# Batching the product of probabilities and V: sixteen pieces in four bursts instead of fourteen places

## The chip, the cores and the metric

One NeuronCore of one Trainium2 chip. The metric is the device time of one execution in microseconds (us), median of several runs. The profile is of one execution.

## The reference

Two graph attention layers over 16 graphs of 512 nodes with 256 features, all in float32. Layer 0 has one head whose scores are a sum of two node terms; layer 1 has 8 heads of 32.

```python
x = _layernorm(x + _L0_gnn_ref(x, adj, W_fc, W_attn), axis=-1)
x = _layernorm(x + _L1_gnn_ref(x, adj, Wq, Wk, Wv, Wg, bg), axis=-1)
# in layer 1, per graph and head:
scores = jnp.where(mask, q @ k.T / sqrt(32), -inf)
attn = softmax(scores)            # 512 x 512
c = attn @ v                      # 512 x 32: the product of this change
gate = sigmoid(concat([c, x]) @ Wg.T + bg)
y = gate * x + (1 - gate) * c
```

## The kernel before

The attention of layer 1 is cut into 32 units per graph, one for each of 8 heads and 4 tiles of 128 query rows. `unit(u)` numbers them so that a quarter of eight units holds four heads and two of the query tiles; quarters 0 and 1 are the first four heads, 2 and 3 the last four.

Every engine has its own program with the same outer shape: a function `step(b, ...)` for graph b that runs over `u` from 0 to 31, and a fixed table (`PE_...`, `DVE_...`, `ACT_...`) that says at which u each other job is put. These tables are the order of each engine's queue; nothing is reordered when it runs. Step b works on three graphs: the attention of graph b (`attend`), the whole of layer 0 and the projections of graph b+1 (`pre`), and the gate, residual and norm of graph b-1 (`post`). The steps -1 to 2 and 13 to 17 are written out, the steps 3 to 12 are a loop that does two of them per turn.

The life of one unit: TensorE multiplies q and k into the PSUM bank `ps_s[u % 2]` (`scores`, L356). VectorE adds the mask, scales and takes the minimum (L632). ScalarE exponentiates and sums into `probs[u % 2]` (L773). TensorE transposes the four 128x128 blocks into `ps_t[u % 2]` (`turn`, L372), two slots after the scores. ScalarE copies them to `probs_t` (L752), or VectorE (L586) for the six units in `BY_VECTOR`, one slot later. The scores of unit u wait for the exponential of unit u-2, the transposes of unit u for the copy of unit u-2.

Once all eight units of a quarter are copied, `attend_v` (L389) multiplies them with v. The product of a quarter is summed over four tiles of 128 keys, `kt` 0 to 3: these are the sixteen pieces of a graph. One piece is four small products, one for each head, that write four different groups of 32 partitions of `ps_c`; a float32 product shows as two matrix instructions, so a piece is 8 of them, 128x32 weights against 128x256. `PE_V` says at which u each piece stands (32 and more means the next step). At a given u TensorE issues the scores of unit u, then the pieces put there, then the transposes of unit u-2, then whatever else the tables put there. The first piece of a quarter waits for the copies of its last unit, the last one signals `c_mm`; `normalise` (L608, at u = 23 and at u = 7 of the next step) waits for that, and so does the copy of a quarter's probabilities into the buffer that the quarter but one before used.

Other jobs of TensorE near the pieces: the v projections at u = 4 to 7 and the query/key projections at 26 to 29 (both L405), transposes of z at 8 to 11 (L462), the products of layer 0 at 11 to 14 and 16 to 19 (L477), the gate at 16, 17, 19 and 21 (L405), transposes for the row sums at 5 and 22 (L398), of x at 23 (L514) and of y at 30 and 31 (L546). VectorE has among others the statistics of y at 30 and 31 (L735, L739), the masks of layer 0 at 1 to 4 (L641), the staging of queries and keys at 27 to 30 (L729) and the copies of v at 9 and 10 (L671); ScalarE has z exponentials at 5, 6, 8, 9 (L792), z copies at 9 to 12 (L799) and the tanh of the gate at 18 and 21 (L817).

Of the kernel before, what the change touches and what calls it, by code (L numbers as in the profile page):

```python
# [39 lines left out]
def two_layer_gat(nc, x, adj, w_fc, w_attn, wq_t, wk_t, wv_t, wg_t, bg, eye, out):  # L40
# [17 lines left out]

    PE_V = (11, 12, 13, 15, 20, 21, 21, 22, 27, 28, 30, 31, 36, 37, 37, 38)
    PE_ROWS1 = 5
    PE_PROJ_V = (4, 5, 6, 7)
    PE_TURN_Z = (8, 9, 10, 11)
# [56 lines left out]
    with ExitStack() as ctx:  # L121
# [219 lines left out]
        def _(pe):  # L341
# [34 lines left out]
            def attend_v(b, qq, kt):  # L376

                half, qh = qq // 2, qq % 2
                if kt == 0:
                    u = qq * Q + Q - 1  # L380
                    pe.wait_ge(p_vector, NV * b + vector_copies(u))
                    pe.wait_ge(p_scalar, (U - NV) * b + scalar_copies(u))
                    if qq == 0:
                        pe.wait_ge(v_done, 2 * b + 2)
                    if qh == 0:
                        wait(pe, c_done, 2 * b + half)
                for j in range(HPH):
                    h = half * HPH + j
                    last = mm(ps_c[j * DK:j * DK + DK, qh * 2 * P:qh * 2 * P + 2 * P], v[:, kt, h * DK:h * DK + DK],  # L389
                              probs_t[:, qq % 2, j, kt], start=(kt == 0), stop=(kt == NT - 1))  # L390
                if kt == NT - 1:
                    last.then_inc(c_mm, 1)
# [15 lines left out]
            def step(b, attend, pre, post, late, ahead, parity=None):  # L408
# [3 lines left out]
                for u in range(U):  # L412
                    if attend:
                        scores(b, u)
                    for n in range(4 * NT):
                        if u == PE_V[n] and attend:
                            attend_v(b, n // NT, n % NT)
                        if u == PE_V[n] - U and post:
                            attend_v(q, n // NT, n % NT)
# [519 lines left out]
```

## Time and profile before

| | |
|---|---|
| time, median of 3 runs | 1129.53 us (1126.66 to 1130.24) |
| span of the profiled execution | 1125.8 us |
| TensorE (PE) busy | 90% |
| TensorE weight loads (PEld) busy | 62% |
| VectorE (DVE) busy | 73% |
| ScalarE (ACT) busy | 73% |
| GpSimd (POOL) busy | 24% |
| mean granted TensorE clock | 0.978 |
| chain that ended last | PE 60%, issue 11%, ACT 10%, DVE 9% |

No time of its own is given for the profiled execution beside its span; the span is 3.7 us below the median and 0.9 us below the fastest run, and what lies around it is thus a few us. Busy shares are means over the whole span and say nothing about which engine sets the pace in one part of it. Matrix instructions are pipelined and their ends are modelled, so prices are read from start to start. In a timeline a bracket such as `[0.75 <-PE ps_s L356]` means that the engine had been idle for 0.75 us and that this wait ended with that instruction of the other engine.

### The profile page before, as it was taken

To read this page: it belongs to the slowest core of one execution; us is meant where nothing else is said; L and a number is where in the kernel's file an instruction comes from. 1 tells how busy PE (TensorE), PEld (TensorE's weight loads), DVE (VectorE), ACT (ScalarE), POOL (GpSimd) and SP (SyncE) were. 2 spreads that over 40 slices of the span, in tenths; PEclk is the share of its full clock that TensorE was granted. 3 is DMA by queue.
4 is the path that set the end of the run, shared out by engine and by line. 5 is a ranking of instruction groups with operands and counts; after the bars stand their busy time and mean duration, and the time that the engine had idled before them with its cause. 6 is when DMAs were issued, how large, how long until landed. Compare 5 with 4: busy or idle time off the path is not lost.

```text
span 1125.8 us, 23985 instructions
## 1 busy us (share of the span) xinstructions
PE 1012.5 (90%) x6916; PEld 700.8 (62%) x6916; DVE 824.3 (73%) x2316; ACT 818.9 (73%) x1953; POOL 272.4 (24%) x307
## 2 busy tenths in 40 slices
PE   4589999999999899998999899998999999999994
PEld 3465666666666666665666566665666666666552
DVE  6487878687787767867686777867778786877761
ACT  2277778787787677777777677876878777787772
POOL 1202223131223213132131322313132221311103
PEclk9799999999999999999999999999999999999997
DMA  4261607044260713517053260714408062340601
GB/s 162 52 155 35 173 2 211 15 111 116 46 180 2 191 37 77 150 24 203 2 148 78 61 167 2 196 30 99 130 10 216 1 177 50 70 100 4 166 1 38
DMA packets 64092, 103.79 MB, mean 92 GB/s; under 512 B 9264, under 2 KB 27088, under 8 KB 63952
## 3 DMA queue, kind: packets, MB, share of 16 engines
q1 hardware_dynamic: 63952, 102.11, 35.7%
q8 instruction: 65, 1.06, 0.4%
q14 instruction: 75, 0.61, 0.2%
HBM read 26.58 MB, written 8.39 MB: 31 GB/s over the span
## 4 chain that ended last, share of the span: by engine, by line
PE 60%; issue 11%; ACT 10%; DVE 9%; POOL 1%; DVEq 1%; ACTq 0%; POOLq 0%
PE misc L405 17%; PE ps_t L372 15%; PE ps_c L389 10%; PE misc L477 9%; PE ps_s L356 7%; ACT probs L773 4%; DVE ps_s L632 3%; ACT z L792 2%; ACT probs_t L752 2%; PE misc L462 1%; DVE z L641 1%; ACT x_t L826 1%; PE misc L546 1%; DVE s_min L632 1%; ACT recip_b L758 1%
## 5 line engine op out<-in xcount | busy, mean ns | idle before, releaser
L632 DVE CUSTOM_DVE_ANT_0 ps_s<-ps_s,mask_add 128x512 f32<-128x512 f32 x512 | 355.6, 696 | 228.5 <-PE ps_s L356 221.6
L773 ACT ACTIVATE probs<-ps_s,s_min 128x512 f32<-128x512 f32 x512 | 354.0, 691 | 212.8 <-DVE s_min L632 135.1
L372 PE MATMUL ps_t<-ident,probs 128*128 128x128 f32 x2048 | 330.4, 285 | 16.7 <-ACT probs_t L752 16.4
L372 PEld LDWEIGHTS ps_t<-ident,probs 128*128 128x128 f32 x2048 | 232.9, 142 | 158.6 <-issue 92.1
L356 PE MATMUL ps_s<-qk_pack 128*128 128x512 f32 x512 | 256.4, 501 | 33.9 <-ACT probs L773 17.3
L752 ACT COPY probs_t<-ps_t 128x512 f32<-128x512 f32 x416 | 244.9, 589 | 9.3 <-issue 9.1
L389 PE MATMUL ps_c<-probs_t,v 128*32 128x256 f32 x2048 | 157.5, 391 | 1.5 <-ACT probs_t L752 0.8
L356 PEld LDWEIGHTS ps_s<-qk_pack 128*128 128x128 f32 x512 | 98.5, 192 | 71.0 <-ACT probs L773 32.6
L477 PE MATMUL misc<-x_in,z_t 128*128 128x256 f32 x512 | 131.7, 382 | 0.0
L773 ACT ACTIVATION_READ_ACCUMULATOR probs<-ps_s,s_min 128x1 f32 x512 | 101.7, 199 | 0.0
L477 PEld LDWEIGHTS misc<-x_in,z_t 128*128 128x128 f32 x512 | 88.8, 192 | 7.3
L389 PEld LDWEIGHTS ps_c<-probs_t,v 128*32 128x32 f32 x2048 | 44.3, 108 | 78.2 <-issue 69.2
L405 PE MATMUL misc<-x_hi,w_hi 128*128 128x512 f32 x192 | 87.3, 455 | 2.4 <-DVE x_lo L717 2.3
L405 PE MATMUL misc<-x_lo,w_hi 128*128 128x512 f32 x192 | 76.2, 397 | 0.0
L405 PE MATMUL misc<-x_hi,w_lo 128*128 128x512 f32 x192 | 75.6, 394 | 0.0
L870 POOL TENSOR_SCALAR z<-z,f 128x512 f32<-128x512 f32 x64 | 48.3, 756 | 101.1 <-DVE z_max L641 101.1
L632 DVE DVE_READ_ACCUMULATOR2_ANT s_min<- 128x1 f32 x512 | 72.2, 141 | 0.0
L586 DVE COPY probs_t<-ps_t 128x512 f32<-128x512 f32 x96 | 65.8, 686 | 6.8 <-PE ps_t L372 6.8
L881 POOL TENSOR_SCALAR neg_mean<-mean_var 128x2 f32<-128x2 f32 x16 | 3.1, 191 | 276.4 <-DVE mean_var L702 276.4
L462 PE MATMUL misc<-ident,z 128*128 128x128 f32 x256 | 41.6, 288 | 29.3 <-DVE v L671 17.1
L844 POOL TENSOR_SCALAR var_eps<-mean_var 128x2 f32<-128x2 f32 (+1 forms) x48 | 9.3, 194 | 236.0 <-DVE mean_var L739 134.4
L857 POOL TENSOR_SCALAR mask_add<-adj_in 128x1024 bf16<-128x1024 int32 x15 | 55.3, 3690 | 40.6 <-DVE s_min L632 40.5
(76 smaller groups left out, 1445.7 us busy)
## 6 DMA issues: line engine op xcount, KB each, us to landing
qk_pack<-stage SPq DMA_DIRECT2D x512, 128.0 KB, 2.6
adj_in<-adj SPq DMA_DIRECT2D x16, 1024.0 KB, 6.9
x_in<-x SPq DMA_DIRECT2D x16, 512.0 KB, 3.7
out<-y_out SPq DMA_DIRECT2D x16, 512.0 KB, 3.8
probs_t<-wq_t SPq DMA_DIRECT2D x1, 256.0 KB, 6.9
probs_t<-wk_t SPq DMA_DIRECT2D x1, 256.0 KB, 7.1
probs_t<-wv_t SPq DMA_DIRECT2D x1, 256.0 KB, 7.4
probs_t<-wg_t SPq DMA_DIRECT2D x1, 256.0 KB, 7.5
```

Source lines behind the costliest of these rows:

```text
L356: mm(ps_s[u % 2][:], qk_pack[:, h, 0, qt * P:qt * P + P], qk_pack[:, h, 1], start=True, stop=True).then_inc(s_mm, 1)
L372: last = nc.tensor.transpose(ps_t[u % 2][:, kt * P:kt * P + P], probs[:, u % 2, kt * P:kt * P + P], ident[:])
L389: last = mm(ps_c[j * DK:j * DK + DK, qh * 2 * P:qh * 2 * P + 2 * P], v[:, kt, h * DK:h * DK + DK], probs_t[:, qq % 2, j, kt], start=(kt == ...
L405: last = mm(dst, a, c, start=start and n == 0, stop=stop and n == len(pairs) - 1)
L462: last = nc.tensor.transpose(bank[:, mt * P:mt * P + P], z[:, t, mt * P:mt * P + P], ident[:])
L477: last = mm(bank[:, t % 2 * H:t % 2 * H + H], z_t[:, mt, t * P:t * P + P], x_in[:, nxt, mt], start=(mt == 0), stop=(mt == NT - 1))
L586: vec.tensor_copy(probs_t[:, qq % 2, j, :, r * P:r * P + P], ps_t[u % 2][:].rearrange("p (k q) -> p k q", k=NT)).then_inc(p_vector, 1)
L632: vec.tensor_tensor_reduce(ps_s[u % 2][:], ps_s[u % 2][:], mask_add[:, par, qt], -SCALE, BIG, ALU.add, ALU.min, s_min[:, u:u + 1]).then_in ...
L752: nc.scalar.copy(probs_t[:, qq % 2, j, :, r * P:r * P + P], ps_t[u % 2][:].rearrange("p (k q) -> p k q", k=NT)).then_inc(p_scalar, 1)
L773: fun(probs[:, u % 2], ps_s[u % 2][:], ACT.Exp, bias=s_min[:, u:u + 1], scale=-1.0, accum_out=s_sum[:, h, qt:qt + 1]).then_inc(s_exp, 1)
L857: gp.tensor_scalar(mask_add[:, par, 0:2], adj_in[:, 0:2], 0.0, MASKED, ALU.is_equal, ALU.mult).then_inc(mask_a, 1)
L870: gp.tensor_scalar(z[:, t], z[:, t], f12[:, nxt, 0, t:t + 1], 1.0, ALU.add, ALU.mult).then_inc(z_added, 1)
```

## The change

The sixteen places in `PE_V` become four, each holding the four pieces of one quarter. The bursts stand at u = 12, 21, 28 and 37 (u = 5 of the next step). The order of the pieces, their operands and their waits are as before; no other table changes.

```diff
-    PE_V = (11, 12, 13, 15, 20, 21, 21, 22, 27, 28, 30, 31, 36, 37, 37, 38)
+    PE_V = (12, 12, 12, 12, 21, 21, 21, 21, 28, 28, 28, 28, 37, 37, 37, 37)
```

## Rows read from the trace of the kernel before

**Rows 1.** The page, busy us, share of the span, instructions.

```profile
PE 1012.5 (90%) x6916; PEld 700.8 (62%) x6916; DVE 824.3 (73%) x2316; ACT 818.9 (73%) x1953; POOL 272.4 (24%) x307
```

**Rows 2.** Groups by line: busy us, mean ns, idle before, releasers.

```profile
L389 PEld LDWEIGHTS ps_c<-probs_t,v 128*32 128x32 f32 x2048 | 44.3, 108 | 78.2 <-issue 69.2 <-DVE probs_t L586 3.4
```

**Rows 3.** Timeline of TensorE in slots 24, 27, 29: start, us, instruction.

```profile
627.25 0.60 PE L372 MATMUL ps_t<-ident,probs 128*128 128x128 f32 x4
627.68 0.49 PE L356 MATMUL ps_s<-qk_pack 128*128 128x512 f32 x1
...
634.93 0.40 PE L356 MATMUL ps_s<-qk_pack 128*128 128x512 f32 x1
635.26 0.64 PE L389 MATMUL ps_c<-probs_t,v 128*32 128x256 f32 x8
...
636.24 0.47 PE L405 MATMUL misc<-x_hi,w_hi 128*128 128x512 f32 x1
...
637.71 0.39 PE L356 MATMUL ps_s<-qk_pack 128*128 128x512 f32 x1
637.94 0.60 PE L372 MATMUL ps_t<-ident,probs 128*128 128x128 f32 x4
638.29 0.47 PE L405 MATMUL misc<-x_hi,w_hi 128*128 128x512 f32 x1
```

**Rows 4.** Timeline of TensorE, two and three pieces in a row.

```profile
620.32 1.07 PE L389 MATMUL ps_c<-probs_t,v 128*32 128x256 f32 x16
...
1100.50 1.50 PE L389 MATMUL ps_c<-probs_t,v 128*32 128x256 f32 x24 [0.77 <-ACT probs_t L752]
```

**Rows 5.** Windows: length, busy by engine, granted clock, DMA share, GB/s.

```profile
core 0: us, PE busy (x) PEld busy (x) DVE busy (x) ACT busy (x) POOL busy (x), PEclk, DMA share, GB/s
574.94:595.59 20.65, 18.75 (x151) 12.82 (x143) 20.25 (x57) 17.27 (x44) 7.00 (x9) 1.00 0.89 239
...
913.69:919.74 6.05, 4.73 (x27) 3.05 (x26) 5.55 (x18) 4.58 (x12) 2.88 (x6) 0.94 0.86 186
```

**Rows 6.** Timeline from unit 30's scores to slot 9 of the next graph.

```profile
574.40 0.40 PE L356 MATMUL ps_s<-qk_pack 128*128 128x512 f32 x1
...
574.94 0.70 DVE L632 CUSTOM_DVE_ANT_0 ps_s<-ps_s,mask_add 128x512 f32<-128x512 f32 x1 [0.75 <-PE ps_s L356]
...
576.42 0.76 DVE L735 BATCH_NORM_STATS2 stats<-misc 128x6 f32<-128x256 f32 x2 [0.18 <-PE misc L546]
...
589.40 0.69 DVE L632 CUSTOM_DVE_ANT_0 ps_s<-ps_s,mask_add 128x512 f32<-128x512 f32 x1
...
595.72 0.65 PE L462 MATMUL misc<-ident,z 128*128 128x128 f32 x4 [1.07 <-DVE v L671]
```

**Rows 7.** Timeline, scores of units 4 to 6, exponential of unit 3.

```profile
583.43 0.50 PE L356 MATMUL ps_s<-qk_pack 128*128 128x512 f32 x1 [0.19 <-ACT probs L773]
...
584.42 0.69 ACT L773 ACTIVATE probs<-ps_s,s_min 128x512 f32<-128x512 f32 x1
...
585.64 0.39 PE L356 MATMUL ps_s<-qk_pack 128*128 128x512 f32 x1
...
588.63 0.40 PE L356 MATMUL ps_s<-qk_pack 128*128 128x512 f32 x1
```

**Rows 8.** Timeline of slots 10 and 11.

```profile
598.23 0.60 ACT L799 COPY z_t<-misc 128x512 f32<-128x512 f32 x1
...
599.22 0.60 PE L462 MATMUL misc<-ident,z 128*128 128x128 f32 x4
```

**Rows 9.** Timeline of slots 22 to 25.

```profile
623.74 0.69 ACT L817 ACTIVATE th<-misc,half_b 128x512 f32<-128x512 f32 x1 [0.86 <-PE misc L405]
...
625.21 0.69 ACT L773 ACTIVATE probs<-ps_s,s_min 128x512 f32<-128x512 f32 x1 [0.30 <-PE ps_t L372]
...
629.13 0.66 PE L372 MATMUL ps_t<-ident,probs 128*128 128x128 f32 x4 [0.95 <-ACT probs_t L752]
```

**Rows 10.** Timeline, scores of units 4 and 5 of graph 13.

```profile
919.74 0.77 PE L356 MATMUL ps_s<-qk_pack 128*128 128x512 f32 x1
...
923.11 0.39 PE L356 MATMUL ps_s<-qk_pack 128*128 128x512 f32 x1
```

## The prediction

> I number the units of a graph 0 to 31 and call "slot u" what TensorE issues from the scores product of unit u to that of unit u+1. Slots 32 to 38 of a graph are slots 0 to 6 of the next; with a dash (5') they belong to the graph that follows.
>
> **What bounds the kernel now.** I read the page first. TensorE is busy 90% of the span [rows 1], and the chain that ended last is 60% TensorE's. That invites the answer "TensorE is the bound everywhere". The page cannot say where it is not, so the timeline of one steady graph came next, all engines side by side, with one question: who waits for whom? The other steady graphs that I looked at repeat it within hundredths. Three kinds of stretch come out.
>
> - Slots 10 to 22 and 26 to 29: TensorE's instructions stand back to back, VectorE waits for scores (0.75 us before unit 30's mask [rows 6]). What is added to TensorE here lengthens the graph.
> - From the scores of unit 30 to the copy of v in slot 9 of the next graph: VectorE is busy 20.25 of 20.65 us [rows 5]. It does the graph's last masks, two rounds of statistics, the next graph's masks of both layers, the leaky steps and copies, and TensorE waits 1.07 us for it at the end [rows 6]. TensorE's time before that end is worth nothing unless it makes VectorE wait.
> - Slots 23 to 25: ScalarE sets the pace. Its tanh waits 0.86 us for the gate product of slot 21, and from there it works with one hole of 0.30 us until TensorE, having waited 0.95 us, may go on at 629.13 [rows 9].
>
> **What a piece costs.** A piece is 8 matrix instructions (four heads, each in two passes). Slot 27 with one piece takes 634.93 to 636.24 = 1.31 us up to its projection; slot 29 without one takes 637.71 to 638.29 = 0.58 [rows 3]. So a piece alone costs 0.73. Where the next slot follows directly (15 and 20), the transposes need 627.25 to 627.68 = 0.43 instead of 0.35 without a piece [rows 3], and taking the piece out saves 0.65. One piece is busy 0.64 us [rows 3], two in a row 1.07, three in a row 1.50 [rows 4]: each further piece costs 0.43. Nothing shows four in a row; I take 0.43 again. It would be between 0 (fully overlapped) and 0.73 (as if alone), and it is nearest to the step from two to three.
>
> The weight loads of the pieces take 0.11 us each [rows 2], eight to a piece: 0.87 us, if nothing hid them. The Trainium skill (TensorE: Matmul & The Clock Gate, "The mechanism") says that a weight load overlaps running products only where it targets other row groups, and these loads all use the same 128 rows. By that rule a further piece would cost 0.87 instead of 0.43, and the bursts would be some 1.3 us dearer each. The step of 0.43 in this trace speaks against it, and the sum goes by the step.
>
> The pieces stand in 14 slots now, twelve single and two double, and in 4 slots after. TensorE's work per graph: before 12 x 0.73 + 2 x (0.73 + 0.43) = 11.1, after 4 x (0.73 + 3 x 0.43) = 8.1, so 3.0 us less per graph (0.2 less than that in slots 15 and 20). Nothing else is removed or added: the same instructions, DMAs and copies; one wait for the copies at the head of each burst as before. What the 3.0 us are worth depends on the stretch they fall in.
>
> **Quarter 0** (11, 12, 13, 15 to 12). Slot 11 loses 0.73 of work, but its transposes of z wait for ScalarE's copy, which ends at 598.23 + 0.60 = 598.83; with an estimated 0.14 of handover they start at 598.97 and not 599.22 [rows 8]: -0.25. Slot 12 gets three more pieces, +1.29; slot 13 gives -0.73, slot 15 -0.65. Sum -0.34. The scores of unit 16 may then come up to 0.05 us too soon for the exponential of unit 14, which I neglect.
>
> **Quarter 1** (20, 21, 21, 22 to 21). Slot 20 -0.65, slot 21 +0.86: the gate product at its end comes 0.21 later. The tanh waits for it, and ScalarE's chain to 629.13 follows. The 0.30 hole in it waits for transposes that stood behind the piece in slot 22; with the piece gone it closes to about nothing, -0.28. Slot 22's 0.73 goes into TensorE's 0.95 wait. Sum -0.07.
>
> **Quarter 2** (27, 28, 30, 31 to 28). This is where the change costs. Two pieces move from behind the last query/key projection to ahead of it: slot 27 -0.73, slot 28 +1.29, so the scores of unit 30 come 0.56 later, and with them the start of VectorE's stretch. The 0.73 + 0.73 saved behind it fall into that stretch. They only save VectorE's wait for the y transposes, 0.18 [rows 6], and the smaller same one of slot 31, 0.3 together. Sum +0.26. If both savings counted in full the sum would be -0.90; if none, +0.56.
>
> **Quarter 3** (slots 4', 5', 5', 6' to 5'). Slot 4' saves 0.73, of which the scores of unit 5' may use little: they need the exponential that starts at 584.42 and lasts 0.69, so with the 0.15 of handover that I estimate they start at 585.26, not 585.64. Slot 5' is 588.63 - 585.64 = 2.99 [rows 7], now 3.85, so the scores of unit 6' start at 589.11. VectorE masks 0.54 after such a start (574.94 against the scores that started at 574.40), so at 589.65, where it was ready at 589.40 [rows 6]: +0.25. Slot 6' is 0.73 shorter, but VectorE's stretch lasts until slot 9'.
>
> **The sum.** -0.34 - 0.07 + 0.26 + 0.25 = +0.10 us per graph, 15 graphs, +1.5. In the last graph the last piece no longer stands ahead of the closing gate projection: -0.7 at most. Together +0.8 on the profiled span of 1125.8 us, which stands 3.7 us under the median of the runs (1129.53): 1130.3. Where the loop turns over (four times), VectorE's stretch is interrupted; I take VectorE's own restart, not TensorE's, to end that, so the sum is the same there. The wait for the copies ahead of a burst is met: unit 7's copy is done before slot 11 now, and the three others stand one slot later than their earliest or more. Behind a burst stand the transposes and the next scores; ScalarE and VectorE idle meanwhile, and have nothing late but what is counted. SP issues the head packs off VectorE's staging of slots 27 and 28, which comes 0.7 sooner with slot 27, and passes nothing new.
>
> **Rivals.**
> 1. *TensorE is the bound after all.* Then 3.0 (2.9) us per graph come back: 16 x 2.9 = 46 us, 1083 us. For: 90% busy. Against: the 20.25 of 20.65 us of VectorE [rows 5]. A partial form is more likely: the waits that I charge in slots 11 and 4'/5' and the late start of VectorE's stretch are met by slack that I do not see, leaving -0.3 to -0.8 per graph: 1117 to 1126 us.
> 2. *The lower clock at each graph boundary (slower).* After the change TensorE does 3 x 0.73 = 2.2 us less work between the scores of units 30 and 5', 574.40 to 585.64 = 11.2 us [rows 6, 7], because three pieces leave it. In the stretch from 574.94 TensorE is busy 18.75 of 20.65 us and the granted clock is 1.00 [rows 5]. Once, without a turn of the loop, it was busy only 4.73 of 6.05 us, and there the clock fell from 2.4 to 1.2 GHz for the last of it, mean 0.94 [rows 5]. Slot 4' then took 919.74 to 923.11 = 3.37 us [rows 10] instead of 583.43 to 585.64 = 2.21 [rows 7]: 1.16 dearer. Decides if the thinner stretch is enough for it at most boundaries: 11 ordinary ones x 1.16 = +13, 1143 us; at a third of them, +4, 1135. Against: at the other ordinary boundaries the clock stays up now, and what falls into slots 0' to 3' is hidden, since VectorE sets the pace there. The skill's same page ("Loop structure matters more than you think") likewise warns that gaps between dense bursts let the clock fall.
> 3. *The burst starves the others (slower).* Four pieces plus a projection hold TensorE for 4.07 us in slot 28 and 3.85 in slot 5'. If a fourth piece costs 0.73, or ScalarE's queue, in which several functions wait in order, loses another 0.2 to 0.3 in each of four bursts, it is +1 per graph: 1145 us. Against: ScalarE and VectorE both catch up after slots of 3.0 us now. The extreme of it: every piece pays its eight loads in full, 0.87 - 0.43 = 0.44 more for each of three further pieces, 1.3 per burst, 5.3 per graph, 1214 us. That is the skill's rule above; two and three in a row do not show it.
>
> **How the numbers follow.** A change under 0.3% (3.4 us, about what a measurement of this kernel can tell from none) spans 1126.1 to 1132.9. My forecast, no difference, 0.44; lower clock 0.20, starving 0.13, its extreme 0.01; TensorE bound in part 0.18, in full 0.04. Part of the slower cases (lower clock seldom) stays within 0.3%, as does some of the partial gain. Faster 0.21, same 0.46, slower 0.33. The range 1119 to 1142 leaves out the full gain and the slower cases at full price.
>
> **What would show it.** Bursts of 32 matrix instructions of about 1.93 us. Slot 27 at 0.73 less, slot 28 near 4.07. VectorE still busy throughout from unit 30's mask to the copy of v, that stretch 0.3 shorter at its head, with a new wait of about 0.25 for the scores of unit 6'. A longer wait of the z transposes in slot 11. TensorE's busy time down by tens of us with the span unchanged. I am wrong if VectorE's stretch shrinks by more than 0.3, if the granted clock falls at ordinary boundaries, or if the fourth piece costs other than 0.43.

## The result: 1.2% slower, and the profile after

| | before | after |
|---|---|---|
| time, median of 4 runs each, same chip | 1129.47 us (1126.66 to 1130.24) | 1140.84 us (1139.49 to 1142.77) |
| ratio, 95% interval | | 1.0117 [1.0095, 1.0139] |
| span of the profiled execution | 1125.8 us | 1137.7 us |
| mean granted TensorE clock | 0.978 | 0.967 |

The profiled execution of after took 1139.49 us, 1.8 more than its span. The forecast was 1130.3, no difference that can be measured; the time lies 10.5 us above it, inside the range and on the slower side. Of the kernels below, one execution of q0_only took 1930.03 us; its ratio goes by the other seven.

The page of after answers to [rows 1]:

```profile
span 1137.7 us, 23995 instructions
...
PE 1007.0 (89%) x6916; PEld 733.4 (64%) x6916; DVE 827.0 (73%) x2316; ACT 816.6 (72%) x1953; POOL 272.7 (24%) x307
...
PE 57%; DVE 13%; issue 10%; ACT 10%; POOL 1%; DVEq 1%; ACTq 0%; POOLq 0%
PE misc L405 17%; PE ps_t L372 12%; PE misc L477 9%; PE ps_c L389 8%; PE ps_s L356 7%; DVE ps_s L632 5%; ACT probs L773 4%; ACT z L792 2%; ACT probs_t L752 1%; DVE z L641 1%; DVE s_min L632 1%; DVE x_hi L715 1%; ACT z_t L799 1%; DVE x_lo L717 1%; PE misc L462 1%
```

TensorE has the same 6916 instructions, its busy time is 5.5 us less (tens of us were foretold as a sign), and the span is longer. In the chain that ended last VectorE rose from 9% to 13%, and two of its lines that no term of the prediction names stand in it, L715 and L717.

The group of the product (busy us, mean ns, idle before) answers to [rows 2]:

```profile
L389 PE MATMUL ps_c<-probs_t,v 128*32 128x256 f32 x2048 | 123.8, 382 | 0.8 <-ACT probs_t L752 0.8
...
L389 PEld LDWEIGHTS ps_c<-probs_t,v 128*32 128x32 f32 x2048 | 60.2, 109 | 52.6 <-issue 19.7
```

Before, the product was busy 157.5 us. It now takes 33.7 less, as the change intends, and each weight load is as long as it was.

**Where the time went.** The starts of the scores products of both traces give, for each stretch of slots, after minus before. In us per graph, graphs 1 to 14; "forecast" is what the terms of the prediction say:

```
slots       ordinary graph   forecast   other graphs
10 to 15        -0.38          -0.34
16 to 19        +0.20           0
20 to 22        -0.58          -0.52
23 to 25        +0.39          +0.45    the last two together: -0.19 and -0.07
26               0.00           0       +0.60 to +0.68 in 1, 2, 4, 6, 8, 12; +1.70, +1.58 in 10, 13
27 to 29        +0.58          +0.56    +0.67 to +0.70 in those six; +1.12, +1.16 in 10, 13
30 to 9'        -0.14          -0.05
sum             +0.07          +0.10
```

The sum of an ordinary graph comes out as forecast, in part because its misses cancel: slots 10 to 19 give back 0.16 less, slots 20 to 25 and 30 to 9' 0.12 and 0.09 more. Slot 26 doesn't, in 8 of 15 graphs. Those cost 8 x (0.66 + 0.1) = about 6.1 us, and in graphs 10 and 13 a fall of the clock beside it some 2.9 more. With 15 x 0.07 = 1.1 that is 10.1 of the 11.9 us of span; the first graph is 1.4 longer up to slot 10, and the small rest is made of both signs, at the loop turns and where the clock fell in one of the two executions only.

**Slot 26 of graph 8, after.** Timeline, all engines (start, us, instruction, idle before):

```profile
629.99 0.69 ACT L817 ACTIVATE th<-misc,half_b 128x512 f32<-128x512 f32 x1 [0.86 <-PE misc L405]
...
631.60 0.69 DVE L632 CUSTOM_DVE_ANT_0 ps_s<-ps_s,mask_add 128x512 f32<-128x512 f32 x1
...
632.54 3.65 POOL L857 TENSOR_SCALAR mask_add<-adj_in 128x1024 bf16<-128x1024 int32 x1 [2.55 <-DVE s_min L632]
...
634.12 0.43 DVE L715 CAST x_hi<-x_t 128x512 fp32r<-128x512 f32 x1
...
635.04 0.66 PE L372 MATMUL ps_t<-ident,probs 128*128 128x128 f32 x4 [0.95 <-ACT probs_t L752]
635.19 1.28 DVE L715 CAST x_hi<-x_t 128x512 fp32r<-128x512 f32 x1
...
636.50 0.69 DVE L717 TENSOR_TENSOR x_lo<-x_t,x_hi 128x512 fp32r<-128x512 f32 x1
...
637.25 0.50 PE L405 MATMUL misc<-x_hi,w_hi 128*128 128x512 f32 x1 [0.39 <-DVE x_lo L717]
```

Read it from the end. TensorE's first query/key projection waits 0.39 us for `x_lo`, which waits for the second cast to `x_hi`, and that cast takes 1.28 us. The first cast, 128x512 like it, took 0.43. The long one ends at 636.47, just behind GpSimd's mask for the next graph (L857), which ends at 636.19. The same two instructions of the same graph before:

```profile
626.86 3.72 POOL L857 TENSOR_SCALAR mask_add<-adj_in 128x1024 bf16<-128x1024 int32 x1 [2.98 <-DVE s_min L632]
...
629.27 0.42 DVE L715 CAST x_hi<-x_t 128x512 fp32r<-128x512 f32 x1
```

The cast came 2.41 us after the start of GpSimd's mask then, and comes 2.65 after it now. And in graph 7 of after, an ordinary one:

```profile
567.17 3.90 POOL L857 TENSOR_SCALAR mask_add<-adj_in 128x1024 bf16<-128x1024 int32 x1 [2.61 <-DVE s_min L632]
...
569.76 0.42 DVE L715 CAST x_hi<-x_t 128x512 fp32r<-128x512 f32 x1
```

2.59 us: here the cast is short and GpSimd's mask is 0.25 longer. One of the two pays, and 0.06 us decides which. In the loop's two halves the distance differs by these 0.06 us in both kernels (2.35 and 2.41 before, 2.59 and 2.65 after), so every second graph of the loop pays.

**Why the distance changed.** GpSimd starts this mask once VectorE has masked unit 23. In slot 22 a piece left TensorE, so the scores of unit 23, and VectorE's mask of it, come sooner against everything that hangs on ScalarE. Measured from the tanh, that mask starts at 631.60 - 629.99 = 1.61 us where before it started 2.17 after the tanh of [rows 9]; the second cast only moved from 5.53 to 5.20.

**The other steps.** Timeline of slot 28 of graph 7, then of slots 5', 6', 9' and 11' behind it:

```profile
574.71 0.40 PE L356 MATMUL ps_s<-qk_pack 128*128 128x512 f32 x1
575.03 1.93 PE L389 MATMUL ps_c<-probs_t,v 128*32 128x256 f32 x32
...
578.77 0.39 PE L356 MATMUL ps_s<-qk_pack 128*128 128x512 f32 x1
...
591.27 0.50 PE L356 MATMUL ps_s<-qk_pack 128*128 128x512 f32 x1
591.70 1.93 PE L389 MATMUL ps_c<-probs_t,v 128*32 128x256 f32 x32
...
595.21 0.39 PE L356 MATMUL ps_s<-qk_pack 128*128 128x512 f32 x1
...
595.75 0.70 DVE L632 CUSTOM_DVE_ANT_0 ps_s<-ps_s,mask_add 128x512 f32<-128x512 f32 x1 [0.25 <-PE ps_s L356]
...
602.01 0.65 PE L462 MATMUL misc<-ident,z 128*128 128x128 f32 x4 [1.35 <-DVE v L671]
...
605.18 0.66 PE L462 MATMUL misc<-ident,z 128*128 128x128 f32 x4 [0.24 <-ACT z_t L799]
```

A burst takes 1.93 us, to the hundredth what three steps of 0.43 behind 0.64 give. Slot 28 takes 578.77 - 574.71 = 4.06 (forecast 4.07), slot 5' 595.21 - 591.27 = 3.94 (3.85). VectorE has the new wait of 0.25 for the scores of unit 6', the z transposes of slot 11 a wait of 0.24 for ScalarE. All these were named.

The stretch of [rows 5], same columns, and behind it slot 26 and its surroundings in graph 10:

```profile
581.37:601.89 20.52, 17.76 (x134) 12.63 (x132) 20.04 (x57) 17.35 (x44) 7.01 (x9) 1.00 0.90 242
770.00:775.00 5.00, 3.86 (x14) 2.64 (x15) 4.93 (x10) 2.82 (x8) 1.87 (x1) 0.82 0.01 3
775.00:780.00 5.00, 5.00 (x46) 3.41 (x44) 3.43 (x7) 3.49 (x8) 2.39 (x1) 0.84 0.00 0
```

VectorE still fills the graph boundary (20.04 of 20.52 us) and in this stretch the clock stays at 2.4 GHz. It falls to 1.2 GHz elsewhere: in graph 10 right behind the waits of 0.95 and 0.39 us in slots 25 and 26.

### The profile page after: what moved, and what is told of

Same layout as the page of the kernel before. It is cut to its first block, busy times and chain, and to the rows that moved or that the text cites. A ratio compares the mean times of both kernels' runs of the same rounds, so it can differ in the third digit from the quotient of the medians.

```text
span 1137.7 us, 23995 instructions
## 1 busy us (share of the span) xinstructions
PE 1007.0 (89%) x6916; PEld 733.4 (64%) x6916; DVE 827.0 (73%) x2316; ACT 816.6 (72%) x1953; POOL 272.7 (24%) x307
## 3 DMA queue, kind: packets, MB, share of 16 engines
q8 instruction: 65, 1.06, 0.4%
## 4 chain that ended last, share of the span: by engine, by line
PE 57%; DVE 13%; issue 10%; ACT 10%; POOL 1%; DVEq 1%; ACTq 0%; POOLq 0%
PE misc L405 17%; PE ps_t L372 12%; PE misc L477 9%; PE ps_c L389 8%; PE ps_s L356 7%; DVE ps_s L632 5%; ACT probs L773 4%; ACT z L792 2%; ACT probs_t L752 1%; DVE z L641 1%; DVE s_min L632 1%; DVE x_hi L715 1%; ACT z_t L799 1%; DVE x_lo L717 1%; PE misc L462 1%
## 5 line engine op out<-in xcount | busy, mean ns | idle before, releaser
L372 PEld LDWEIGHTS ps_t<-ident,probs 128*128 128x128 f32 x2048 | 243.1, 144 | 127.1 <-ACT probs_t L752 65.9
L356 PE MATMUL ps_s<-qk_pack 128*128 128x512 f32 x512 | 260.9, 510 | 40.6 <-ACT probs L773 27.0
L389 PE MATMUL ps_c<-probs_t,v 128*32 128x256 f32 x2048 | 123.8, 382 | 0.8 <-ACT probs_t L752 0.8
L389 PEld LDWEIGHTS ps_c<-probs_t,v 128*32 128x32 f32 x2048 | 60.2, 109 | 52.6 <-issue 19.7
L857 POOL TENSOR_SCALAR mask_add<-adj_in 128x1024 bf16<-128x1024 int32 x15 | 56.1, 3742 | 35.0 <-DVE s_min L632 34.9
```

Of the source, the lines that this page charges most:

```text
L356: mm(ps_s[u % 2][:], qk_pack[:, h, 0, qt * P:qt * P + P], qk_pack[:, h, 1], start=True, stop=True).then_inc(s_mm, 1)
L372: last = nc.tensor.transpose(ps_t[u % 2][:, kt * P:kt * P + P], probs[:, u % 2, kt * P:kt * P + P], ident[:])
L857: gp.tensor_scalar(mask_add[:, par, 0:2], adj_in[:, 0:2], 0.0, MASKED, ALU.is_equal, ALU.mult).then_inc(mask_a, 1)
```

## The experiments

Each kernel is the one before with another `PE_V`, or the one after with one edit. All ratios are against the kernel before.

### One quarter at a time

```diff
-    PE_V = (11, 12, 13, 15, 20, 21, 21, 22, 27, 28, 30, 31, 36, 37, 37, 38)
+ q0_only: (12, 12, 12, 12, 20, 21, 21, 22, 27, 28, 30, 31, 36, 37, 37, 38)
+ q1_only: (11, 12, 13, 15, 21, 21, 21, 21, 27, 28, 30, 31, 36, 37, 37, 38)
+ q2_only: (11, 12, 13, 15, 20, 21, 21, 22, 28, 28, 28, 28, 36, 37, 37, 38)
+ q3_only: (11, 12, 13, 15, 20, 21, 21, 22, 27, 28, 30, 31, 37, 37, 37, 37)
+ q1_back: (12, 12, 12, 12, 20, 21, 21, 22, 28, 28, 28, 28, 37, 37, 37, 37)
```

Quarter 0 alone: 

> Only quarter 0 batched. Sum theory: slots 10 to 16 together 0.34 us shorter (0.38 as the batched kernel showed), slot 16 0.2 longer, so -0.2 per graph, -3 us (-0.3%), all casts 0.42 us. Clock theory: nothing is taken from the graph boundary, so no new fall there. Against it: a fall of the clock in slots 10 to 16 costs 0.7 in some graphs and eats the gain.

Quarter 1 alone: 

> Only quarter 1 batched, the others as before. Collision theory: about half of the graphs show a cast of 1.2 to 1.3 us and a slot 26 that is 0.66 us or more longer, span 4 to 9 us above before's 1125.8, the clock falling in one or two slots 26. Against it (the casts are long because of the boundary or of quarter 2): all casts 0.42 us and the span within 2 us of before.

Quarter 2 alone: 

> Only quarter 2 batched. Sum theory: slots 27 to 30 together 0.56 us longer, slots 30 to 0' 1.4 shorter, of which 0.3 is kept, so +0.26 per graph, +4 us on the span (0.35%), all casts short. Clock theory: the clock falls at boundaries that are undisturbed in the kernel before, span +8 or more.

Quarter 3 alone: 

> Only quarter 3 batched. Sum theory: slots 4 to 10 together 0.3 us longer, nothing else, so +0.25 to +0.3 per graph, +4 to +5 us (0.4%). If the wait of VectorE for unit 6's scores is the cause, the row before slot 6's mask shows it and the copy of v comes 0.25 later.

After with quarter 1 as before: 

> Batched in quarters 0, 2 and 3; quarter 1 as in the kernel before. Collision theory (the burst of quarter 1 empties slot 22, so that GpSimd's mask starts earlier against VectorE's casts and one cast takes 1.2 to 1.3 instead of 0.42 us): no long cast, slot 26 back to 2.35 us in every graph, span some 7 to 9 us under the batched kernel's 1137.7, near 1130. Clock theory (thinner stretches at the graph boundary let the clock fall, whatever quarter 1 does): span stays above 1134, the clock still falls. Sum theory (quarter 2 is what costs): span within 2 us of 1137.

| kernel | median us | ratio, 95% | ratio as us of 1128 | forecast term x 15 |
|---|---|---|---|---|
| q0_only | 1125.10 | 0.9971 [0.9960, 0.9982] | -3.3 | -5.1 |
| q1_only | 1134.70 | 1.0046 [1.0024, 1.0067] | +5.2 | -1.1 |
| q2_only | 1132.66 | 1.0040 [1.0017, 1.0063] | +4.5 | +3.9 |
| q3_only | 1133.74 | 1.0048 [1.0026, 1.0070] | +5.4 | +3.1 with the tail |
| q1_back | 1135.45 | 1.0053 [1.0034, 1.0072] | +6.0 | +1.9 |

The singles add up: -0.29 + 0.46 + 0.40 + 0.48 = +1.05% against the 1.17% of all four. Quarter 1 has the wrong sign, and with it put back the change loses half of its cost. In q1_only's trace 8 second casts take 1.18 to 1.27 us and slot 26 is 0.6 to 0.7 longer in those graphs (+1.64 in graph 12, with a fall of the clock); in q1_back's none is long and slot 26 is as before in all. The 6.0 us that q1_back still costs are about the sum of the three other singles (-3.3 + 4.5 + 5.4 = 6.6), and more than the +1.9 of their terms.

### Which move of quarter 1 does it

```diff
+ q1_20: (..., 21, 21, 21, 22, ...)   the piece leaves slot 20, the one in slot 22 stays
+ q1_22: (..., 20, 21, 21, 21, ...)   the piece leaves slot 22, the one in slot 20 stays
```

> The kernel before with one piece moved: quarter 1 at 21, 21, 21, 22 (slot 20 gives its piece to 21, slot 22 keeps its own). Collision theory: slot 22 is what matters, so all casts stay at 0.42 us and slot 26 at 2.35; slot 20 -0.72, slot 21 +0.43: -0.3 per graph, -4 us (ratio 0.996). If the burst itself or slot 20 makes the cast long: long casts in some graphs, and the span at or above before.

> The kernel before with the other piece moved: quarter 1 at 20, 21, 21, 21 (slot 22 emptied). Collision theory: GpSimd's mask starts earlier against the casts, one cast of 1.2 to 1.3 us in about half of the graphs, slot 26 0.6 to 0.7 longer there, and slot 21's 0.43 more comes on top less what ScalarE's chain gives back (0.28): +0.15 per graph and +0.75 in eight graphs, +7 to +9 us (ratio 1.007). Otherwise all casts 0.42 and +2 us.

q1_20 took 1125.68 us, 0.9978 [0.9968, 0.9989]; q1_22 1137.33, 1.0080 [1.0059, 1.0100]. Timeline of graph 8 in q1_20, GpSimd's mask and the second cast:

```profile
626.30 3.72 POOL L857 TENSOR_SCALAR mask_add<-adj_in 128x1024 bf16<-128x1024 int32 x1 [2.69 <-DVE s_min L632]
...
628.72 0.42 DVE L715 CAST x_hi<-x_t 128x512 fp32r<-128x512 f32 x1
```

The same in q1_22, with TensorE's first projection:

```profile
629.69 3.65 POOL L857 TENSOR_SCALAR mask_add<-adj_in 128x1024 bf16<-128x1024 int32 x1 [2.83 <-DVE s_min L632]
...
632.34 1.28 DVE L715 CAST x_hi<-x_t 128x512 fp32r<-128x512 f32 x1
...
634.40 0.58 PE L405 MATMUL misc<-x_hi,w_hi 128*128 128x512 f32 x1 [0.40 <-DVE x_lo L717]
```

The distance is 2.65 us here and 2.42 in q1_20. Emptying slot 22 makes the cast late, and the move out of slot 20 is a gain of 0.2% by itself.

### GpSimd's mask two units later

```diff
-                wait(pool, s_masked, U * (g - 2) + 3 * Q)
+                wait(pool, s_masked, U * (g - 2) + 3 * Q + 2)
```

> The batched kernel with one wait changed: GpSimd's front mask waits for two more masks of VectorE (after unit 25 instead of unit 23), which puts it behind the casts. Collision theory: all casts 0.42 us, slot 26 2.35 us in every graph, no fall of the clock there, span 7 to 10 us under the batched kernel. If GpSimd's mask has nothing to do with it: casts as long as before, span unchanged. If the later mask delays GpSimd's sum ahead of the y transposes: a new wait at slot 30, span longer.

It is the kernel after, and GpSimd only waits for VectorE's mask of unit 25 instead of unit 23. 1133.44 us, 1.0043 [1.0028, 1.0059]: 0.7% better than after, with every move of the change in place. Timeline, same graph:

```profile
634.17 0.42 DVE L715 CAST x_hi<-x_t 128x512 fp32r<-128x512 f32 x1
...
635.60 0.47 PE L405 MATMUL misc<-x_hi,w_hi 128*128 128x512 f32 x1
...
636.18 3.65 POOL L857 TENSOR_SCALAR mask_add<-adj_in 128x1024 bf16<-128x1024 int32 x1 [7.21 <-DVE s_min L632]
```

GpSimd starts behind both casts, all are short, and slot 26 is as before in every graph. So the collision is the cause of the excess in slot 26, not TensorE's order in itself. It is not the whole loss: 4.9 us are left. Of these 15 x 0.10 = 1.5 are what the ordinary graphs of this trace show. Its other long stretches lie where the clock is low: slots 4 to 9 of graph 5, behind a loop turn, are 1.8 longer than in other graphs, slots 10 to 15 of that graph 0.75, and slots 4 to 9 of graphs 6 and 10, where the loop doesn't turn, 0.37 and 0.30.

### The lower clock in quarter 3

```diff
 q3_fill: q3_only, and in `turn`:
-                for kt in range(NT):
+                for kt in list(range(NT)) * (3 if u == 7 else 1):
```

It does unit 7's four transposes three times, the repeats writing the same values again, which fills part of TensorE's wait in slot 9 with work.

> Only quarter 3 batched, and the transposes of unit 7 done three times instead of once (the same values into the same bank), which puts some 0.7 us of TensorE work into its wait of 1.35 us for the copy of v in slot 9. Clock theory (that wait is what lets the clock fall in slots 9 to 11, 1.06 us each in five graphs of the profile): no fall in slots 9 to 11, slots 10 to 16 as in the kernel before, ratio near 1.003 instead of 1.0048. Otherwise (the clock falls for another reason, or the extra work delays slot 9): ratio 1.005 or more, the falls stay.

q3_only's slots 10 to 15 are 1.06 us longer in graphs 3, 5, 7 and 9; in graph 1 the clock fell earlier, in slot 9. Timeline of TensorE in slots 9 and 10 of graph 9 in q3_only:

```profile
671.58 0.65 PE L462 MATMUL misc<-ident,z 128*128 128x128 f32 x4 [1.35 <-DVE v L671]
...
672.37 1.06 PE L372 MATMUL ps_t<-ident,probs 128*128 128x128 f32 x4
```

The wait for v has grown from 1.07 to 1.35 us [rows 6], and right behind it four transposes take 1.06 us instead of 0.60 to 0.66. Windows of q3_only, columns as in [rows 5]: a mean granted clock of 0.72, so part of the stretch at 1.2 GHz.

```profile
670.00:675.00 5.00, 3.65 (x21) 2.56 (x22) 2.97 (x9) 5.00 (x14) 2.67 (x2) 0.72 0.88 202
```

Timeline of q3_fill, the tripled transposes in slot 9 and the wait behind them:

```profile
667.68 1.53 PE L372 MATMUL ps_t<-ident,probs 128*128 128x128 f32 x12
669.68 0.65 PE L462 MATMUL misc<-ident,z 128*128 128x128 f32 x4 [0.48 <-DVE v L671]
```

Windows of q3_fill, the same stretch of its graph 9, which comes 1.9 us earlier:

```profile
668.10:673.10 5.00, 4.13 (x36) 2.94 (x34) 3.51 (x10) 4.99 (x14) 2.69 (x2) 1.00 0.88 199
```

The clock stays up and the 1.06 are gone. One execution of each could differ by chance, since the falls do not come in all; but the granted clock is 0.976 or more in all six runs of q3_fill and in three of seven of q3_only. The times don't tell the two apart, 1.0045 [1.0029, 1.0061] against 1.0048. Two reasons show: slots 10 to 15 of q3_fill are some 0.1 longer in most graphs, and the falls come in some executions only. q3_only's seven runs lie at 1129.8 to 1132.9 us where it was 0.978 or more (three runs) and at 1133.7 to 1138.4 where it was 0.969 to 0.972 (four). What the falls cost on average isn't resolved.

### Moving work instead of cutting switches

If the place decides and not TensorE's amount of work, pieces taken out of slots 27 and 28 and put behind the scores of unit 30, where VectorE sets the pace, should win with all 14 places kept.

```diff
+ q2_late: (11, 12, 13, 15, 20, 21, 21, 22, 30, 31, 33, 34, 36, 37, 37, 38)
```

> The kernel before with quarter 2's four pieces at 30, 31, 33 and 34 instead of 27, 28, 30 and 31: the opposite move to the batched kernel's. Sum theory: slots 27 to 30 lose 2 x 0.73 = 1.46 us, the two pieces go into VectorE's stretch where TensorE waits 0.64 and more, and cost there under 0.3: -1.2 to -1.4 per graph, -18 to -21 us, ratio 0.982 to 0.984. If TensorE is the bound everywhere: no change at all, since its work is the same.

1108.15 us, 0.9826 [0.9810, 0.9843]. Timeline of the scores of units 28, 29 and 30, and VectorE's mask of unit 30:

```profile
559.97 0.39 PE L356 MATMUL ps_s<-qk_pack 128*128 128x512 f32 x1
...
562.02 0.39 PE L356 MATMUL ps_s<-qk_pack 128*128 128x512 f32 x1
...
564.08 0.40 PE L356 MATMUL ps_s<-qk_pack 128*128 128x512 f32 x1
564.41 0.64 PE L389 MATMUL ps_c<-probs_t,v 128*32 128x256 f32 x8
564.63 0.70 DVE L632 CUSTOM_DVE_ANT_0 ps_s<-ps_s,mask_add 128x512 f32<-128x512 f32 x1 [0.76 <-PE ps_s L356]
```

Slot 28 takes 562.02 - 559.97 = 2.05 us where it took 637.71 - 634.93 = 2.78 [rows 3]. Slots 27 to 29 are 1.42 us shorter per graph, two pieces' worth, and slots 0' to 3' pay back 0.13.

```diff
+ best1: (15, 15, 15, 15, 21, 21, 21, 22, 30, 31, 33, 34, 35, 36, 37, 38)
+ best2: (15, 15, 15, 15, 21, 21, 21, 22, 31, 32, 33, 34, 36, 36, 37, 38)
```

> Quarter 0 as one burst at 15, quarter 1 at 21, 21, 21, 22, quarter 2 at 30, 31, 33, 34, quarter 3 one by one at 35, 36, 37, 38. Sum theory: the gain of the late quarter 2 (-1.3 per graph), -0.4 from the burst of quarter 0, -0.2 from quarter 1, up to -0.1 from quarter 3: -1.9 per graph, -28 us, ratio 0.975. Collision theory: slot 22 keeps its piece, so all casts stay at 0.42 us. If TensorE is the bound everywhere: -10 us at most from the four switches saved.

> As the fastest so far (quarter 0 at 15 four times, quarter 1 at 21, 21, 21, 22), with quarter 2 at 31, 32, 33, 34 and quarter 3 at 36, 36, 37, 38. Sum theory: VectorE's wait of 0.18 for the y transposes goes, slots 0 to 4 get back some of the 0.32 that pieces at 33 to 35 cost: -0.1 to -0.3 per graph against that kernel, ratio 0.969 to 0.971. If a piece in slot 0 delays the row transposes that the masks of layer 0 need: no change or 1 to 3 us slower than that kernel (0.972 to 0.974).

best1 is the fastest: 1096.28 us, 0.9717 [0.9696, 0.9737]. best2, with quarter 2 one slot later, misses: 1108.70, 0.9832 [0.9810, 0.9854]. Its ordinary graphs are shorter still than best1's, by 0.25 to 0.37 us in 5, 7 and 9, but slots 0 to 3 are 3.64 to 4.67 us longer than in the kernel before at each of the four loop turns. Timeline of TensorE and ScalarE behind one:

```profile
501.55 0.79 PE L356 MATMUL ps_s<-qk_pack 128*128 128x512 f32 x1 [3.35 <-issue]
502.27 1.07 PE L389 MATMUL ps_c<-probs_t,v 128*32 128x256 f32 x4
504.62 1.07 PE L389 MATMUL ps_c<-probs_t,v 128*32 128x256 f32 x4 [1.28 <-issue]
...
506.86 0.69 ACT L773 ACTIVATE probs<-ps_s,s_min 128x512 f32<-128x512 f32 x1 [4.25 <-PE ps_t L372]
```

The piece in slot 0' is the first thing behind the turn; it stands still for 1.28 us halfway at the lower clock, and ScalarE waits 4.25 us, the turn included, for the transposes behind it. Why it stops halfway stays open.

## Why the prediction was wrong

**The step that failed** is the term of quarter 1: "Slot 22's 0.73 goes into TensorE's 0.95 wait. Sum -0.07", and with it "ScalarE and VectorE idle meanwhile, and have nothing late but what is counted". It took work out of a slot and asked only TensorE and ScalarE what follows. GpSimd's mask was never placed on the same time axis as VectorE's casts, though its start hangs on the scores that come sooner, and it ran beside them before. Forecast -1.1 us; q1_only measured +5.2, q1_22 and mask_later show how. That is the larger part of the miss; with the collision gone the change still costs 4.9 us (mask_later) where +0.8 was forecast, and a part of that is the lower clock, under rival 2.

- **Even where there is no collision** the 0.73 went elsewhere. The 0.95 wait is 0.95 still. Slot 23 is 0.38 longer instead: TensorE reaches the transposes of x (L514) sooner and stands 0.2 us there for ScalarE's copy to `recip_b` (L758) and 0.2 in which the trace shows no releaser; before it stood for nothing. The closing of ScalarE's 0.30 hole came as forecast, and more: from the tanh to the end of TensorE's wait it is 635.04 - 629.99 = 5.05 us where it was 5.39. Net -0.19 instead of -0.07; slot 20 also gave 0.73 and not 0.65.
- **Quarter 0**, -0.34: slots 10 to 15 measured -0.38. But slot 16 is 0.20 longer. That is not the wait that I neglected: the scores of unit 16 start without one. It is a wait that I did not see, of the transposes of unit 14 for ScalarE's copy, shown at their weight load in graph 8 of after; before, none stands there, where slot 15 is a piece longer.

```profile
614.26 0.42 PEld L372 LDWEIGHTS ps_t<-ident,probs 128*128 128x128 f32 x4 [0.29 <-ACT probs_t L752]
```

The quarter is the one gain of the change, 0.3%, 1.8 us less than its term.
- **Quarters 2 and 3**, +0.26 and +0.25: right in place and about right in size. The 0.56 ahead of unit 30's scores came as 0.58, VectorE's new wait as 0.25; per ordinary graph q2_only's trace has +0.18 and q3_only's +0.29. In time q2_only costs 4.5 us where 3.9 were forecast, more than 15 x 0.18 = 2.7: the lower clock adds to it. q3_only costs 2.3 more than its term; its runs at a granted clock of 0.978 or more are 1.9 to 5.0 us above before's 1127.9, the others 5.8 to 10.5.
- **A further piece at 0.43**: right, 1.93 for the burst. By the rule of the Trainium skill that the prediction weighed (TensorE: Matmul & The Clock Gate, "The mechanism") a burst would take 0.64 + 3 x 0.87 = 3.25 us, an estimate; the trace disagrees, each load is still 109 ns and hidden.
- **Tail**, -0.7: from unit 27 of the last graph to the end of the span the difference is -0.03, and -0.01 in q3_only. The gain did not come.
- **A slot misnamed**: the rows at 634.93 to 636.24 that [rows 3] and the prediction put in slot 27 are slot 28 of graph 8. It too held one piece, so the price of 0.73 stands.
- **Rival 1**, TensorE is the bound: refuted. TensorE lost 33.7 us of the product's busy time for a slower kernel, and q2_late gains 1.7% with all of it.
- **Rival 2**, the lower clock: true in part. At most boundaries without a loop turn the clock stays 1.00, but in after it falls in slots 3 and 4 of graph 3 (windows: length, busy by engine, clock, as in [rows 5]), where it stayed up before:

```profile
250.00:255.00 5.00, 5.00 (x22) 3.96 (x22) 5.00 (x15) 4.80 (x12) 2.49 (x4) 0.66 0.82 213
```

It costs some 0.45 us there, not 1.16. The traces of mask_later, q1_back and q2_only have such falls too, one or two each, at 0.3 to 0.8 us. In all runs of the four kernels with quarter 2 in slot 28 the granted clock is 0.965 to 0.975; in those of the kernel before it is 0.972 to 0.983. How much of the loss that is, no experiment separates. The clock also falls behind the waits in slots 25 and 26 of graphs 10 and 13, some 2.9 us in the profiled execution of after, and behind the one in slot 9 of graph 12, where slots 10 to 15 are 0.7 longer: places where nothing hides it.
- **Rival 3**, the burst starves the others: not as told. A fourth piece costs no more than a third, and the waits of TensorE that no term had stand in slots 16 and 23, each behind a slot that lost its piece and not right behind a burst.

The forecast of "same" rested on four small terms that nearly cancel, +0.10 per graph. The ordinary graph measured +0.07, closer than its terms are, which is luck; what was missed was the half of the graphs that are not ordinary.

## What to carry to other kernels

Ask of each piece of work not how often the engine switches but whose pace rules where it stands: the same pieces in fewer bursts lost 1.2%, and two of them moved from a TensorE stretch into a VectorE stretch, in 14 places as before, gained 1.7% (q2_late). best1, which adds bursts where they gain, has 2.8%. When an edit makes one engine earlier, put every engine that its results release on one time axis with its neighbours, the lightly loaded ones too: GpSimd, at 24% busy, was behind more than half of the loss here. And an interval of 0.24 us between two engines' starts can switch a cost on and off, so compare all repetitions of a loop body, not one.

## What the runs showed of the hardware

**A cast beside GpSimd's mask.** The second cast by its distance from the start of the mask, in the traces of before, after, q1_only, q1_20 and q1_22:

```
cast starts after GpSimd by   cast    GpSimd's mask
2.35 us                       0.42    3.66
2.41                          0.42    3.72
2.59                          0.42    3.90
2.65                          1.28    3.65
2.75 (graphs 1, 2, 13)        1.18    3.65
no overlap (mask_later)       0.42    3.65
```

The long cast is 1.27 to 1.28 us in the loop and in graph 12. Each time it ends 3.93 us after the mask's start.

A cast that starts up to 2.60 us in delays the mask by what it reaches beyond about 2.76 (2.41 + 0.42 = 2.83 gives +0.07, 2.59 + 0.42 = 3.01 gives +0.25). One that starts at 2.65 or 2.75 ends 0.28 behind the mask's end. That looks like one resource that the first to come holds, and that the mask takes for its last 0.9 us or so. Not all of VectorE's work seems to need it: the subtraction to `x_lo` starts 2.87 us into the mask of graph 8 before, beside that last part, and takes its usual 0.69. The Trainium skill (SBUF — State Buffer, "Who interferes with whom") has such a lock between a copy or cast of VectorE in a two-port mode and GpSimd, held for the whole of the first one. The order "who comes first" agrees with these rows; "for the whole" doesn't, since casts pass undisturbed 1.3 and 2.4 us into the mask. That it is this lock was not tried by itself.

**Four products of 32 columns stay cheap in long bursts**: 1.07, 1.50 and 1.93 us for two, three and four pieces.

**A wait of 1.35 us can bring the clock down, but not each time**: the transposes behind a wait of 1.35 us ran at 1.2 GHz in four graphs of q3_only's trace, and at 2.4 GHz with the wait at 0.48 in q3_fill's. The same wait of 1.35 in graph 8 of after was followed by transposes at full speed.
